# One engine's image loop written out: TensorE in a convolution-attention kernel

**Profiler page.** One profiled execution on the slowest core, in us unless ns is written; L12 is line 12 of the kernel. 1 busy time (PEld: TensorE's weight loads), 2 busy tenths in 40 slices (PEclk: granted clock), 3 DMA queues, 4 the chain that ended last, 5 costly groups with the idle time before them and its releaser, 6 DMA issues.

```text
span 3128.4 us, 90952 instructions
## 1 busy us (share of the span) xinstructions
PE 2989.1 (96%) x36928; PEld 2037.3 (65%) x36928; DVE 2596.4 (83%) x3197; ACT 2403.5 (77%) x2993; POOL 480.7 (15%) x678
## 2 busy tenths in 40 slices
PE   6999999999999999999999999999999999999997
PEld 5676666666666666666666666666676666766664
DVE  5898878978788887888878888788887878878986
ACT  5887877878777777777778778687786877868785
POOL 0211121112111121112111121111211121111210
PEclk9999999999999999999999999999999999999999
DMA  3224324242243322334233342332423224243133
GB/s 99 50 40 81 72 36 106 43 87 61 41 101 55 80 59 50 89 60 85 49 61 77 60 85 49 69 76 53 92 53 77 66 46 102 46 76 72 39 76 92
DMA packets 459647, 212.32 MB, mean 68 GB/s; under 512 B 407952, under 2 KB 407952, under 8 KB 459152
## 3 DMA queue, kind: packets, MB, share of 16 engines
q1 hardware_dynamic: 459152, 205.58, 31.2%
HBM read 71.30 MB, written 33.55 MB: 34 GB/s over the span
## 4 chain that ended last, share of the span: by engine, by line
PE 86%; issue 4%; DMA 3%; DVE 3%; ACT 2%; POOL 1%; SPq 0%; ACTq 0%; DVEq 0%
PE ps_pv L932 24%; PE ps_score L911 21%; PE ps_dense L889 12%; PE ps_dense L893 11%; PE ps_dense L891 10%; PE ps_dense L948 3%; PE ps_dense L950 3%; PE ps_dense L949 3%; DMA out<-x_res 1%; DMA x_res<-in_x 1%; DVE probs L724 1%; ACT e_tile L530 1%; DVE x_res L751 0%; DVE probs L715 0%; ACT x_res L557 0%
## 5 line engine op out<-in xcount | busy, mean ns | idle before, releaser
L530 ACT ACTIVATE e_tile<-ps_score,shift 128x1024 f32<-128x1024 f32 x1024 | 1121.5, 1116 | 461.3 <-PE ps_score L911 337.3
L724 DVE TENSOR_TENSOR probs<-e_tile,probs 128x1024 f16<-128x1024 f32 x1024 | 1248.1, 1231 | 69.6 <-ACT probs L537 59.5
L932 PEld LDWEIGHTS ps_pv<-v_pair,probs 128*128 128x128 f16 x24576 | 785.4, 98 | 157.8 <-issue 134.5
L911 PE MATMUL ps_score<-qkT 64*128 64x512 f16 x6144 | 771.8, 385 | 101.4 <-issue 84.1
L932 PE MATMUL ps_pv<-v_pair,probs 128*128 128x65 f16 (+1 forms) x24576 | 832.6, 194 | 3.6 <-DVE probs L724 2.6
L889 PE MATMUL ps_dense<-wpT_hi,x_hi 128*128 128x512 f32 x1536 | 640.9, 417 | 8.5 <-ACT arena L498 3.5
L893 PE MATMUL ps_dense<-wpT_hi,x_lo 128*128 128x512 f32 x1536 | 603.1, 393 | 0.0
L891 PE MATMUL ps_dense<-wpT_lo,x_hi 128*128 128x512 f32 x1536 | 601.2, 391 | 0.0
L911 PEld LDWEIGHTS ps_score<-qkT 64*128 64x128 f16 x6144 | 262.7, 95 | 459.4 <-issue 191.6
L537 ACT ACTIVATE probs<-e_tile 128x1024 f16<-128x1024 f32 x512 | 541.6, 1058 | 24.4 <-ACT e_tile L530 0.4
L715 DVE CAST probs<-e_tile 128x1024 f16<-128x1024 f32 x512 | 356.8, 697 | 172.3 <-PE ps_pv L932 109.9
(11 more groups left out here) (50 smaller groups left out, 1750.0 us busy)
## 6 DMA issues: line engine op xcount, KB each, us to landing
x_raw<-in_x SPq DMA_DIRECT2D x128, 256.0 KB, 3.2
x_res<-in_x SPq DMA_DIRECT2D x128, 256.0 KB, 3.2
out<-x_res SPq DMA_DIRECT2D x128, 256.0 KB, 2.7
arena<-in_w_proj SPq DMA_DIRECT2D x24, 128.0 KB, 3.1
qkT<-arena SPq DMA_TRANSPOSE x128, 5.5
resT<-res_split SPq DMA_TRANSPOSE x128, 3.4
arena<-in_w_out SPq DMA_DIRECT2D x1, 1024.0 KB, 8.1
```

Of the source, the lines that this page charges most:

```text
L530: act.activation(e_tile[:, t % 2, :, :], ps_score[:, t % 2, :, :], ACT.Exp, bias=shift[:, 0:1], scale=1.0 / (QK_UP * QK_UP)).then_inc(exp_ ...
L724: dve.tensor_tensor(probs_of(b, t, 1), e_tile[:, t % 2, :, :], probs_of(b, t, 0), ALU.subtract).then_inc(probs_low, 1)
L911: mm = pe.matmul(ps_score[:, t % 2, h, :], k[rows, k_part, :], q[rows, :, q_part, :], start=(i == 0), stop=(i == 2))
L932: mm = pe.matmul(ps_pv[:, h, o:o + n], probs_of(b, t, part)[:, h, queries], v[:, cols], start=(j == 0 and it == 0 and part == 0 and cols.s ...
```

**Timings so far.**

| | us | share of the span |
|---|---|---|
| median of 3 runs | 3130.0 | |
| profiled execution, its own time | 3130.55 | |
| its span | 3128.4 | |
| PE busy | 2989.1 | 96% |
| DVE busy | 2596.4 | 83% |
| ACT busy | 2403.5 | 77% |
| POOL busy | 480.7 | 15% |
| chain that ended last: PE | | 86% |
| chain that ended last: issue | | 4% |

**Task.**

```python
def _L0_conv_ref(x, w_proj, w_out):
    ...
    wp = normalize_weight(w_proj)[:, :, 0, 0] / fan_in
    wo = normalize_weight(w_out)[:, :, 0, 0] / fan_in
    xf = x.reshape(B, C, N)
    h = jnp.einsum('oc,bcn->bno', wp, xf)
    qkv = h.reshape(B, N, n_heads, 3 * d_k)
    q, k, v = jnp.split(qkv, 3, axis=-1)
    q = pixnorm(q) * scale
    k = pixnorm(k) * scale
    v = pixnorm(v)
    attn = jnp.einsum('bihd,bjhd->bijh', q, k)
    attn = jax.nn.softmax(attn, axis=2)
    res = jnp.einsum('bijh,bjhd->bihd', attn, v)
    res = res.reshape(B, N, C)
    res = jnp.einsum('oc,bnc->bon', wo, res).reshape(B, C, H, W)
    ...
    return (a_c * x + b_c * res) / div
```

**Change tried.** TensorE joins SyncE in having all of images 1 to 14 written out; the image's number becomes a constant in TensorE's program. Its order of tasks and its semaphore counts stay as they are. ACT, DVE and POOL keep their loop.

```diff
             for s in range(-span, 0):
                 task(0, s, opening)
             body(0, prev=False)
-            if eng is nc.sync:
+            if eng in (nc.sync, nc.tensor):
                 for b in range(1, B - 1):
                     body(b)
             else:
                 with eng.Fori(1, B - 1) as b:
                     body(b)
```

**Predicted.** It took TensorE, busy 96% of the span, as the bound: at most 84 + 17 = 101 us could go (3029 us), but with ACT's and DVE's jumps kept it took 5 us per turn, 65 us, giving 3065 us, range 3032 to 3100.

**Effect.** Run time went down by 3.6%.

| | before | after |
|---|---|---|
| median, us | 3128.45 (4 runs, 3126.65 to 3157.09) | 3022.09 (4 runs, 3019.99 to 3023.89) |
| span of the profiled execution, us | 3128.4 | 3020.0 |
| PE busy, us | 2989.1 | 2961.8 |
| PE idle (span less busy), us | 139.3 | 58.2 |
| PE's mean granted clock | 0.983 | 0.997 |

The ratio of after to before is 0.9639, with a 95% interval of 0.9583 to 0.9695. Idle time fell by 81.1 us and busy time by 27.3 us: the 108.4 us by which the span is shorter.

What follows compares the result with a forecast made beforehand.

Steps and rivals of the forecast that it cites:

- 84.1 us of "issue" in 13 pieces: TensorE's idle time ahead of the scores, in pieces of up to 6.7 us; claimed as 6.5 us per jump back.
- a jump of between 3 us and 5.9 us: ACT's and DVE's kept loop jumps: about 3 us would give 3047 us, ACT's at the full 5.9 us 3091 us.
- 5 us saved per turn: Saving taken for each of TensorE's 13 jumps, a place between 3 us and 6.4 us: 65 us in all.
- the return that the prediction read: One loop return, where ACT stops at 1200.1 us and runs again at 1206.0, and DVE is still until 1209.5.
- ACT's idle time of 5.9 us: ACT's stop from 1200.1 to 1206.0 us; claimed its own jump could cost up to this, hidden behind TensorE's.
- its two cases: ACT's jump at the full 5.9 us: 39 us saved, 3091 us; ACT's and DVE's about 3 us: 83 us, 3047 us.
- the half clock: First twelve score matmuls after a jump take 2.74 us against 1.47 later: 1.3 us more, 17 us in all.
- the prediction's bound: Most that removing TensorE's jump can save: 84 us of issue plus 17 us of slow scores, 101 us, giving 3029 us.
- The feared slower side: TensorE's written-out instructions come in more slowly than the loop's body, a few us per image: 3180 us; over 1% slower 0.04.

**Why the prediction was right about the direction and too small.**

**Right: where the time was.** The prediction read TensorE's 84.1 us of "issue" in 13 pieces as the cost of 13 jumps back. Writing TensorE's images out removed that row and left no new wait of PE in its place. With the loop kept and only the jump announced ahead, the kernel took 3035.34 us against 3130.73, so the cost is in the jump and its fetches, not in running from a register. With two images per turn, six waits of 6.5 us remained and the time was 3079.66 us.

The main cause of the gain is this: TensorE no longer waits for instructions after each jump (84.1 us), and no longer runs at half clock behind each wait (27.3 us less busy time). During these waits the trace shows TensorE's next block of instructions, 16.4 KB, being fetched; at all 13 jumps the branch ended 1.4 to 1.6 us behind the landing of its block. Some 3 us of other idle time came in, which makes the 108.4 us by which the span is shorter. The Trainium skill ("Runtime: NRT & Kernel Launch", Instruction fetch mechanics) says that a taken branch to a target outside the block window forces a DMA fetch before execution can go on. The trace agrees: the taken branches took 3.4 to 3.8 us where the one not taken took 83 ns. TensorE's instruction queue moved 328 blocks before and 289 after; part of that is shorter code, as 1,471 fewer instructions ran (89,481 against 90,952), but with two images per turn, which keeps the loop's code, it moved 307, 21 fewer for seven jumps fewer.

**Wrong: that the jumps of ACT and DVE, which stay, would hold TensorE back.** The prediction left these engines a jump of between 3 us and 5.9 us on the path to the end, took 5 us saved per turn and so forecast 3065 us. This step failed: 108.4 / 13 = 8.3 us went per jump. ACT and DVE do wait for their new turn, 2.6 us and 2.8 us from the branch at the return that the prediction read, but their sequencers reach the branch with almost as much work still queued. In the kernel after, ACT stood still for at most 0.4 us at any of the 13 jumps and DVE for 0.3 to 1.1 us, and writing ACT, DVE and POOL out as well gave 3020.29 us, no different from 3022.09. The prediction took ACT's idle time of 5.9 us as a bound on ACT's own jump, though what ended that idle time was TensorE's scores, and settled between its two cases with no row that put the jump itself on the path. In the kernel before, the instructions of ACT's new turn were there within 0.2 us of the end of its old one at all 13 returns.

**Mis-sized: the half clock, 17 us in the prediction's bound, 27.3 us measured.** The prediction priced it at the scores alone, 1.3 us from one return of the loop. For the scores that was right: their busy time fell by 16.6 us (771.8 to 755.2). The attends behind them, which it left out, fell by 8.3 us (832.6 to 824.3). The return that it read had the shortest wait of the 13 (5.93 us against up to 6.7) and an attend of normal length behind the scores. At six others the attend ran 2.7 to 2.8 us in place of 1.65, and at the remaining six 1.7 to 2.0. So even the "at most 101 us, 3029 us" was too small a bound; the time came out at 3022.

**Right: written-out code does not starve TensorE.** The feared slower side, instructions arriving too late all along, did not come: no issue wait of the scores or attends is among PE's waits after, and the instruction queue moved 4.73 MB in place of 5.37.

**What to carry to other kernels.**

When an engine's idle time carries the name "issue" and its count is that of a loop's returns, read the sequencer's rows on the loop's line: here a branch of 3.4 to 3.8 us beside others of some 50 ns was a wait for instructions. The jump costs only what exceeds the work that the engine still has queued: here TensorE's short matmuls gave 0.6 us of cover, and ACT's and DVE's longer tasks gave 2.7 us against waits of 2.6 and 2.8 us. Announcing the jump keeps the loop and gave most of the gain here (3130 to 3035 us, against 3022 written out), though a shifted head of the loop may have a part in that, as the head's position alone took 3131 to 3075 us. A price of the clock taken from one stall should be checked at several.

**What the runs showed of the hardware that was not expected.**

- The position of a loop's head matters: at the start of one of the 16.4 KB blocks in which instructions are fetched TensorE stood still for 3.3 us per jump, and in the kernel before, where it loaded one set of weights and was then out of instructions, for 6.5 us (42.5 and 84.1 us over 13 jumps). The kernel before fetched 328 blocks of instructions and the one with its head moved 315, one fewer per jump.
- The clock's price is not in proportion to the wait. After 5.9 to 6.7 us the scores ran at half speed at all 13 jumps, after 3.2 to 3.7 us the matmuls ran slow at six of 13, after 1.0 to 1.5 us at none.
- A branch that was announced a whole turn ahead still took 1.3 us in the median. The trace points to a late fetch: at the jump before 1169.66 us the last block ahead of the branch was under way from 1166.83 to 1167.76, from 1.2 us before the branch, and the branch ended at 1169.29, 1.5 us behind the landing. Over the 13 jumps it ended 1.4 to 1.6 us behind that landing, as without the announcement, and the branch was longest, 1.75 us, where the fetch began only 0.6 us ahead of it. Whether an earlier fetch would shorten the branch is open.
